# Running the scan's two pairs side by side, storing t by f in stretches of 32 row pairs, and adding the output during the scan

**Profile.** The page is one execution under the profiler, slowest core; times in us unless marked ns, Lnnn a source line. Parts: engine busy times, 40 slices in busy tenths (PEclk is TensorE's granted clock), DMA queues, the critical chain, the costliest instruction groups (busy, mean ns, idle before and its releaser), DMA issues.

```text
span 809.8 us, 14745 instructions
## 1 busy us (share of the span) xinstructions
PE 743.5 (92%) x3403; PEld 455.0 (56%) x3403; DVE 653.4 (81%) x1123; ACT 471.5 (58%) x811; POOL 148.9 (18%) x94
## 2 busy tenths in 40 slices
PE   7799999899999999999999999999999849999960
PEld 7798888788888733444444443444444316556530
DVE  5866999999952678888888888888888748888888
ACT  5326566345444576666666666565666426888860
POOL 0000000000000012322323232323223300009900
PEclk9989999999999999999999999999999958999995
DMA  9886665556666525544344444444444316007988
GB/s 382 270 323 160 162 163 155 133 143 164 165 160 163 146 79 152 148 127 149 133 143 130 144 131 145 135 143 136 141 141 133 105 47 278 1 0 269 418 337 350
DMA packets 66218, 137.77 MB, mean 170 GB/s; under 512 B 15632, under 2 KB 15760, under 8 KB 64912
## 3 DMA queue, kind: packets, MB, share of 16 engines
q1 hardware_dynamic: 66192, 137.48, 52.8%
HBM read 103.62 MB, written 33.82 MB: 170 GB/s over the span
## 4 chain that ended last, share of the span: by engine, by line
PE 67%; DVE 15%; issue 7%; SPq 4%; DMA 3%; ACT 2%; POOL 1%; DVEq 0%; ACTq 0%; POOLq 0%
PE bank_h L1106 16%; PE bank_h L1147 13%; PE bank_o L1162 13%; PE bank_h L1201 10%; PE bank_w L1155 7%; DVE arena L707 4%; DVE conv_acc L707 3%; PE bank_y L1137 3%; PE bank_t L1129 3%; SPq L355 2%; DVE bank_h L992 1%; PE bank_w L1075 1%; DVE arena L324 1%; DVE field L769 1%; DMA arena<-in_taps 1%
## 5 line engine op out<-in xcount | busy, mean ns | idle before, releaser
L1106 PE MATMUL bank_h<-field,arena 128*128 (+1 forms) x1024 | 224.2, 380 | 4.3 <-ACT arena L566 3.7
L1106 PEld LDWEIGHTS bank_h<-field,arena 128*128 128x128 f32 x1024 | 193.1, 189 | 34.5 <-issue 5.9
L511 POOL TENSOR_TENSOR arena<-t_var,half 128x8 f32<-128x8 f32 x64 | 105.2, 1643 | 546.4 <-DVE t_var L910 546.4
L620 ACT ACTIVATE arena<-bank_h,b_all 128x1024 f32<-128x1024 f32 x128 | 136.4, 1132 | 0.0
L1147 PE MATMUL bank_h<-y_t,w_c 64*128 64x512 f32 x512 | 127.3, 616 | 0.8 <-ACT arena L620 0.8
L563 ACT ACTIVATE field<-bank_h,dwb 128x256 f32 (+1 forms) x128 | 61.1, 477 | 111.9 <-PE bank_h L1106 111.9
L1162 PE MATMUL bank_o<-arena,w_s 128*64 128x512 f32 x512 | 124.0, 605 | 0.0
L634 ACT ACTIVATE arena<-bank_t 128x512 f32<-128x512 f32 x64 | 38.2, 597 | 132.5 <-DVE t_sum L926 132.5
L992 DVE SCALAR_TENSOR_TENSOR bank_h<-field,bn,bank_h 128x256 f32<-128x256 f32 (+1 forms) x228 | 94.5, 464 | 16.7 <-PE bank_h L1201 15.0
L1155 PE MATMUL bank_w<-arena,w_diag 128*128 128x512 f32 x128 | 76.5, 681 | 11.8 <-DVE arena L938 6.8
L959 DVE SCALAR_TENSOR_TENSOR arena<-bank_o,cols,arena 128x512 f32<-128x512 f32 x64 | 48.1, 751 | 39.8 <-PE bank_o L1162 39.8
(11 more groups left out here) (121 smaller groups left out, 840.5 us busy)
## 6 DMA issues: line engine op xcount, KB each, us to landing
arena<-in_taps SPq DMA_DIRECT2D x256, 137.0 KB, 2.9
arena<-in_x_blocks SPq DMA_DIRECT2D x64, 256.0 KB, 2.8
t_dram<-arena SPq DMA_DIRECT2D x64, 256.0 KB, 2.9
arena<-r_dram SPq DMA_DIRECT2D x128, 128.0 KB, 2.9
field<-in_xa SPq DMA_DIRECT2D x6, 2080.0 KB, 16.2
arena<-t_dram SPq DMA_DIRECT2D x24, 512.0 KB, 6.2
out<-arena SPq DMA_DIRECT2D x24, 512.0 KB, 4.1
field<-in_xa SPq DMA_DIRECT2D x4, 1040.0 KB, 8.0
```

What stands on the lines that cost most here:

```text
L511: pool.tensor_tensor(r, t_var[:, (k - 5) % 4, :].rearrange("p (t g) -> p t g", g=2), half[:].rearrange("p (t g) -> p t g", g=2), ALU.pow). ...
L620: nc.scalar.activation(hidden[:, kk % 2, q, :], bank_h[q][:], ACT.Gelu_apprx_tanh, bias=b1_all[:, q:q + 1]).then_inc(gelu_done, 1)
L1106: last = pe.matmul(conv_out[j], tap_ring[:, j, s * TAP_STEP:s * TAP_STEP + P], shifted(s)[:, 2 * m:2 * m + 2, c, 0:ROWS2], start=(s == 0), ...
```

**Old kernel.**

| what | value |
|---|---|
| time, median of 3 | 811.07 us |
| profiled execution, time and span | 811.61 us, 809.8 us |
| TensorE matmul busy | 743.5 us (92%) |
| VectorE busy | 653.4 us (81%) |
| ScalarE busy | 471.5 us (58%) |
| GpSimd busy | 148.9 us (18%) |
| granted TensorE clock, mean | 0.962 |
| DMA | 66,218 packets, 137.77 MB, mean 170 GB/s |

**Reference program.**

```python
def reference(x, ...):                       # x: (B=4, C=64, T=256, F=64) f32
    # 1. ConvNeXt-like block on channels-first data, residual
    v = (x - mean_c(x)) / sqrt(var_c(x) + 1e-6)
    y = conv_general_dilated(v, dw_w, padding=3, feature_group_count=C) + dw_b   # 7x7 depthwise
    y = layernorm_c(y) * ln_g + ln_b
    h = gelu_tanh(y @ w1.T + b1)             # 64 -> 256
    x = x + (h @ w2.T + b2) * ls             # 256 -> 64
    # 2. tokens t: (B, T*F, C); recurrent block, residual
    t = to_tokens(x)
    Wx = ((t - mean_c(t)) / sqrt(var_c(t) + 1e-5)) @ W.T
    Wx = (Wx - mean(Wx)) * rsqrt(var(Wx) + 1e-5) * gamma + beta     # batch norm over all tokens
    def step(yt, wx_t):
        yt = sigmoid(wx_t + yt @ V.T)
        return yt, yt
    _, ys = scan(step, zeros, Wx over the T*F tokens)
    return from_tokens(t + ys)
```

**Modification.** The four chains of the scan are now two pairs times two stretches of 32, all stepped in one round (10 warm steps and 32 others). t is no longer stored block by block: ScalarE copies it into a collecting buffer of two halves, 8 blocks (32 row pairs) each, and four DMAs store a full half by f, in runs of 32 elements. So a tile of t and of the output is one step k of all chains. GpSimd adds tile k when all four chains have made step k, and SyncE stores it; VectorE adds the last two tiles. The last four blocks get their factors without DRAM (GpSimd widens them, TensorE turns them), and the last W matmuls are ordered anew. To make room, rings of x, t and scaled y shrink (4 to 2, 8 to 2, 2 to 1), the squares of t stay in PSUM, the normalised t has one buffer of its own, and several small buffers move into the arena. x of a block is loaded one slot later.

```diff
-T_RING = 8
 R_COLS = 32
+C_BLOCKS = 8
+C_ROWS = C_BLOCKS * BT
+UNROLL = 2 * C_BLOCKS
...
-STREAMS = 4
+STREAMS = 2
...
+CHAINS = [(m, s) for m in range(NP) for s in range(STREAMS)]
...
-OUT_COLS = 1024
-OUT_TILES = NP * T * F // OUT_COLS
-OUT_RING = 11
-LATE_TILES = 8
+OUT_COLS = B * STREAMS * ROWS2
+OUT_TILES = STRETCH
+OUT_RING = 15
 LOAD_LAG = 2
-OUT_T2 = OUT_COLS // P
-TILE_BLOCKS = OUT_COLS // BLOCK
+VECTOR_TILES = 2
...
         r_dram = nc.dram_tensor("r_dram", [4, 2 * BT, P], F32).ap()
-        t_blocks = t_dram.rearrange("j p (h n) -> j h p n", n=BLOCK)
+        t_rows = t_dram.rearrange("k p (x s q) -> x s p k q", x=B, s=STREAMS)
         tap_windows = bass.AP(tensor=taps.tensor, offset=0, ap=[[2 * TAP_ROW, C], [TAP_ROW, 2], [2, F], [1, TAP_WIDTH]])
 
...
+        hidden = arena[:, 2 * BLOCK:10 * BLOCK].rearrange("p (k q n) -> p k q n", k=2, q=2)
+        t_norm = arena[:, 10 * BLOCK:11 * BLOCK]
+        t_tile = arena[:, 11 * BLOCK:17 * BLOCK].rearrange("p (k n) -> p k n", k=2)[:, :, 0:BLOCK]
+        r_wide = tiles_at(12, 2)
+        y_scaled = arena[:, 15 * BLOCK:16 * BLOCK]
+        r_direct = hidden[:, 0].rearrange("p q (h n) -> p (q h) n", n=BLOCK)
+        collected = arena[:, 16 * BLOCK:32 * BLOCK].rearrange("p (h x q) -> p h x q", h=2, q=C_ROWS)
...
@@ -254,25 +258,35 @@
         def block_cols(n):
             return n // PAIR_BLOCKS, (n % PAIR_BLOCKS) * BT
 
-        LAST = BLOCKS + 8
-        LOOP_FROM, LOOP_TO = 2 * T_RING, BLOCKS
+        LAST = BLOCKS + 6
+        DIRECT = BLOCKS - 4
+        AT_END = {66: [58], 67: [59, 60, 61], 68: [62], 69: [63]}
+        LOOP_FROM, LOOP_TO = UNROLL, BLOCKS
         AHEAD = 2
         LATE_SUM, LATE_VAR, LATE_ROOT, LATE_INVERSE = 2, 3, 4, 5
 
-        def wx_block(u):
-
-            return u - 8
...
-            for s in range(STREAMS):
-                body(s, 0)
-            with rolled(eng, 1, STRETCH, MAIN_STEP) as i:
+            for m, s in CHAINS:
+                body(m, s, 0)
+            with rolled(eng, 1, STRETCH - 1, MAIN_STEP) as i:
                 for k in range(MAIN_STEP):
-                    for s in range(STREAMS):
-                        body(s, i + k)
+                    for m, s in CHAINS:
+                        body(m, s, i + k)
+            for m, s in CHAINS:
+                body(m, s, STRETCH - 1)
 
         def square_at(n):
...
         states = field[:, 1:1 + B * REGION].rearrange("p (m x q) -> p m x q", m=NP, q=SLOT)
-        PAIR_TILES = OUT_TILES // NP
-        RING_TILES = OUT_TILES - LATE_TILES
-
-        def add_states(eng, tile, m, j):
-
-            at = tile.rearrange("p (n x t) -> p n x t", n=TILE_BLOCKS, t=BT)
-            y = states[:, m, :, bass.ds(j * OUT_T2, OUT_T2)].rearrange("p x (n t) -> p n x t", t=BT)
-            return eng.tensor_tensor(at, at, y, ALU.add)
+        steps_of = field[:, 1:1 + B * REGION].rearrange("p (x s k q) -> p k x s q", x=B, s=STREAMS, q=SLOT)
+
+        def add_states(eng, tile, k):
+
+            at = tile.rearrange("p (x s q) -> p x s q", x=B, s=STREAMS)
+            return eng.tensor_tensor(at, at, steps_of[:, k, :, :, 0:ROWS2], ALU.add)
+
+        def collect(n, k):
+
+            n = n if isinstance(n, int) else k
+            at = n % C_BLOCKS * BT
+            return collected[:, n // C_BLOCKS % 2, :, at:at + BT]
+
+        def by_row(ap):
+            return ap.rearrange("p (x t) -> p x t", t=BT)
 
         block = ctx.enter_context(nc.Block())
...
 
             sp.wait_ge(square_summed, 4 * B)
             def blocks(u, k):
-                n = u
-                if has(n):
-                    reused(sp, t_ready, n, 4)
-                    sp.dma_start(x_tile[:, k % 4, :], x_blocks[n]).then_inc(
-                        x_tile_in[k % 4], 16)
-                n = u - 4
-                if has(n):
-                    sp.wait_ge(t_ready, n + 1)
-                    kk = (k - 4) % T_RING
-                    sp.dma_start(t_blocks[n // TILE_BLOCKS, n % TILE_BLOCKS], t_tiles[kk]).then_inc(t_stored[kk], 16)
                 n = u - 6
-                if has(n):
+                if has(n) and not direct(n):
                     sp.wait_ge(r_turned, n + 1)
                     for j in range(P // R_COLS):
                         at = j * R_COLS
                         sp.dma_start(r_dram[(k - 6) % 4, :, at:at + R_COLS], r_turn[at:at + 2 * BT, k % 2, :]).then_inc(
                             r_out[k % 2], 16)
                 n = u - 7
-                if has(n):
+                if has(n) and not direct(n):
                     kk = (k - 7) % 4
-                    if not has(n + 1):
+                    if direct(n + 1):
                         sp.wait_ge(t_normed, n - 1)
                     sp.wait_ge(r_out[kk % 2], (n // 2) * 64 + 64)
                     for g in range(2):
                         sp.dma_start(r_wide[g * C:(g + 1) * C, kk % 2, :],
                                      r_dram[kk, g * BT:(g + 1) * BT, :].rearrange("t p -> (t p)").partition_broadcast(C)
                                      ).then_inc(r_in[kk % 2], 16)
+                n = u - 4
+                if has(n) and (k - 4) % C_BLOCKS == C_BLOCKS - 1:
+                    half = (k - 4) // C_BLOCKS % 2
+                    m, t2 = block_cols(n)
+                    sp.wait_ge(t_collected, n + 1)
+                    for e in range(2):
+                        for s in range(STREAMS):
+                            at = e * F + s * STRETCH
+                            sp.dma_start(t_rows[m * 2 + e, s, :, :, bass.ds(t2 - (C_ROWS - BT), C_ROWS)],
+                                         collected[:, half, at:at + STRETCH, :]).then_inc(t_stored[half], 16)
+                n = u - 1
+                if has(n):
+                    reused(sp, t_ready, n, 2)
+                    sp.dma_start(x_tile[:, (k - 1) % 2, :], x_blocks[n]).then_inc(x_tile_in[(k - 1) % 2], 16)
             slots(sp, blocks)
...
             def store_tile(j):
-                m = j // PAIR_TILES
-                sp.wait_ge(tile_sum[m], j - m * PAIR_TILES + 1)
+                if j < OUT_TILES - VECTOR_TILES:
+                    sp.wait_ge(tile_sum, j + 1)
+                else:
+                    sp.wait_ge(last_sum, j - (OUT_TILES - VECTOR_TILES) + 1)
                 sp.dma_start(out[j], out_tile[:, j % OUT_RING, :]).then_inc(tile_out[j % OUT_RING], 16)
 
...
-            for j in range(PAIR_TILES):
...
                 if j >= LOAD_LAG:
                     load_behind(j - LOAD_LAG)
-
-            sp.wait_ge(differ0, 1)
-            for k in range(LATE_TILES):
...
             for k in range(OUT_RING):
-                sp.wait_ge(tile_out[k], 16 * len(range(k, RING_TILES, OUT_RING)))
-            sp.wait_ge(late_out, 16 * LATE_TILES)
+                sp.wait_ge(tile_out[k], 16 * len(range(k, OUT_TILES, OUT_RING)))
...
                                        half[:].rearrange("p (t g) -> p t g", g=2), ALU.pow).then_inc(r_ready, 1)
+                    if direct(n):
+                        pool.wait_ge(r_ready, n + 1)
+                        if direct(n - 2):
+                            pool.wait_ge(r_spread, n - 2 - DIRECT + 1)
+                        pool.wait_ge(down_done, BLOCKS - 1)
+                        to = r_direct[:, n % 2, :].rearrange("p (t g c) -> p t g c", t=BT, g=2)
+                        pool.tensor_tensor(to, r.unsqueeze(3).to_broadcast([P, BT, 2, C]),
+                                           ones[:].rearrange("p (t g) -> p t g", g=2).unsqueeze(3).to_broadcast([P, BT, 2, C]),
+                                           ALU.mult).then_inc(r_widened, 1)
             pool.wait_ge(r_zeroed, 1)
             slots(pool, blocks)
 
...
-            for s in range(STREAMS):
-                pool.wait_ge(state_ready[s], COUNTS[s] + 1)
-            for j in range(PAIR_TILES):
+            for j in range(OUT_TILES - VECTOR_TILES):
                 pool.wait_ge(tile_in[j % OUT_RING], j // OUT_RING * 16 + 16)
-                add_states(pool, out_tile[:, j % OUT_RING, :], 0, j).then_inc(tile_sum[0], 1)
-            compare(pool, 0).then_inc(differ0, 1)
+                for lane, (m, s) in enumerate(CHAINS):
+                    pool.wait_ge(state_ready[lane], COUNTS[s] - (STRETCH - 1 - j))
+                add_states(pool, out_tile[:, j % OUT_RING, :], j).then_inc(tile_sum, 1)
 
             pool.wait_ge(flag_ready, 1)
...
-                    n = wx_block(u - 1)
-                    if has(n):
-                        m, t2 = block_cols(n)
-                        act.wait_ge(wx_seen, n + 1)
-                        keep_wx(bank_w, m, t2).then_inc(wx_kept, 1)
-
+                def keep_done(n):
+                    m, t2 = block_cols(n)
+                    act.wait_ge(wx_seen, n + 1)
+                    keep_wx(bank_w, m, t2).then_inc(wx_kept, 1)
+
+                n = u - 4
+                if has(n):
+                    act.wait_ge(t_ready, n + 1)
```

(151 more changed lines are left out.)

125 lines of the change are left out of this document (57 added, 68 removed).

**Forecast.** The prediction took TensorE's matmuls, 5.71 us a block, to pace the block loop. From 811 us, scan and tail (-40) and drain (-6) gave -46, store bursts +25: 790 us, range 762 to 850.

**After the run.** Change in run time: +5.3%.

The changed kernel takes 854.8 us (median of 4 runs, 853.97 to 856.24) against 811.27 us beside it. The ratio is 1.0534, with a 95% interval of 1.052 to 1.0547. The profiled execution spans 852.1 us, 42.3 us more than the 809.8 us before.

A forecast was written before the change was run, and what follows sets the result against it.

The forecast's parts named there:

- strongest case against itself: Block loop: packets at the full 20 ns make bursts 20 us; seven 13 us stalls outweigh 46 saved, 855 us; slower had 0.35.
- end of the loop: Drain of the block pipeline, where each factor makes a round trip of about 4 us through DRAM: 6 us saved.
- Scan and output: Scan and tail after the loop: 42 rounds instead of 52, adds on GpSimd during the scan; 100 us instead of 140, -40.
- How short packets behave: Block loop: factors wait behind bursts of 16,384 packets of 128 B on one queue, 3 to 13 us each, seven times.
- the short end: Block loop: stalls of about 3 to 4 us a burst, from a range of 3 to 13, adding 25 us.
- those 20 ns: Upper bound per packet, completions included, from three 1 KB stores in the drain with engines 0.03 busy for 1 us.
- 7 us of slack: Block loop: factors needed two blocks later can wait about 7 us behind a burst, taken off each burst.

**Why the prediction was wrong.**

The kernel was forecast at 790 us, faster, in a range of 762 to 850; it takes 854.8 us. The prediction had named 855 us as its strongest case against itself, outside its own range. That this case comes so near is luck: it took 20 ns a packet and seven stalls of 13 us, 91 us; measured were 14.2 ns and seven waits of 10 us, and what the stalls leave behind and an end of the loop that gained nothing made up the rest.

**The main cause.** t is stored after every eight blocks by four DMAs of 4,096 runs of 128 B each, one behind the other on the one queue that also brings the factors and x. While such a store drains, at 14.2 ns a packet on each of 16 engines, SyncE is held at its next issue for 3.0 to 4.0 us, about as long as the store's packets take the engines (3.6 us). Four of them and the load of x behind them take it about 15 us. The factors' next load is issued 18.4 us after the last instead of 5.7, and the product of t and factors waits 9.4 to 10.5 us, seven times: 69.6 us. With refilling and half the clock after each pause the loop is 79.9 us longer. With 4 KB runs and the loop otherwise as changed (t then lies by block, so the output is not the reference's), the kernel took 777.6 us. With the 128 B runs kept but one store in each of four slots, it took 791.9 us; with those stores issued by ScalarE (the last half's by SyncE), 779.6 us. So it is neither the bytes nor the number of packets as such, but a queue held longer than its free time and its lead. Four stores at once on another queue were not tried, so how much of the 75 us the queue alone would give back is open.

**Scan and output: right.** 140 us were to become 100, by 42 rounds in place of 52 and adds on GpSimd during the scan; they became 99.4. The scan itself took 91.9 us instead of 114.5, and what follows it 7.6 us instead of 25.6.

**How short packets behave: the mechanism was right, its size was the step that failed.** The prediction let the factors wait behind a burst of short packets on the one queue. It bounded a packet by 10 to 20 ns, a burst by 10 to 20 us and a stall by 3 to 13 us, seven times. It then called the short end likelier, "since completions are in those 20 ns", and put 25 us into the sum. The trace counts 48 packets, not 24, in the 1 us behind the 20 ns, which makes 11 ns each; so the short end had some reason, but engines that are 0.03 busy are not a burst. Measured in the burst were 14.2 ns, some 15 us of SyncE held, and waits of 9.4 to 10.5 us: by the prediction's own subtraction of 7 us of slack, the middle of the burst's range already gives 8 us a stall, or 56 us. With 80 in place of 25, the sum is 811 - 46 + 80 = 845 us, and the 9 us by which the end of the loop missed its term make it 854. The choice of the end, not the mechanism, turned the sign.

**What a stall leaves behind was not counted.** TensorE was idle for 9.2 us in the burst that was looked at closely, and the granted clock then stands at 0.50, the lower of its two levels, so that the W matmuls take 2.08 us in place of 1.06. Loop loss less waits is 79.9 - 69.6 = 10.3 us, that is 1.5 us a burst; the refilling of the pipeline is in it.

The Trainium skill says that the clock gate lowers TensorE's clock when it idles (TensorE: Matmul & The Clock Gate, "Part 1: The HAM clock gate"). The trace agrees: the granted clock had fallen to 0.50 by the end of those 9.2 us.

**The end of the loop: wrong.** The stretch from the last t to the scan was to give 6 us, since the last four blocks' factors no longer pass DRAM; it took 3.0 us more (31.2 against 28.2). The W matmuls of three earlier blocks now stand ahead of the turn of the last block, two of them at half the clock (2.07 and 2.05 us where the third took 1.10), and GpSimd waits 10.5 us for that block's variance. With 4 KB runs the stretch was 29.8 us with the new end and, in one run, 29.6 us with the old one: there the direct path saved nothing. What makes up the rest was not tried.

**The slack was smaller, and it is there once.** The prediction took 7 us of slack off each burst. In the burst at 384 us SyncE was held for 15.3 us (384.14 to 399.46) and the product waited 10.5 us, so 4.8 us were absorbed: SyncE's free 2.9 us of a slot and the factors' lead of about 2 us. The free time comes again with each slot, the lead does not until SyncE has caught up. With the stores two and two in two slots the kernel still took 839.0 us, where 780 to 800 us had been expected from 7 us of slack in every slot.

The Trainium skill has a fixed cost of each packet in the DMA engine, which weighs on short descriptors to and from HBM (DMA: Bandwidth & Descriptors, "Why small descriptors are slow (HBM only)"). The trace agrees in kind, though it does not show where in the engine the time goes: 128 B at 14.2 ns is 9 B/ns an engine, while 397 GB/s over 16 engines is 24.8 B/ns.

The Trainium skill also says that a DMA engine takes turns between the queues that have work, packet by packet (DMA: Bandwidth & Descriptors, "Queues, rings and completion order"). That is consistent with the stores on ScalarE's queue: from 330 to 640 us the waits for the factors were 60.0 us in the changed kernel, 19.7 us with one store per slot on SyncE, and 0.7 us with the same stores on ScalarE. The experiment cannot show by itself that turns are taken packet by packet.

**What to carry to other kernels.**

Price a scattered store by its packets and by what it holds: take the ns of one packet from a row, multiply it out to the length of the burst, and compare that with the free time of the issuing engine per slot plus a lead that is there once, not with a slack counted anew each time. Loads that the loop waits for belong on a queue without such stores ahead of them, and the stores one per slot; here both together, with the same packets, are worth 75 us, and spreading the stores alone 63 us. And when a term's range crosses the break-even, do not take its kind end without a row for it.

**What the runs showed that was not expected.**

- A store of 4,096 runs is issued in 0.4 to 0.6 us, but the next DMA of the same engine, another store or the load of x, is held for 3.0 to 4.0 us if it comes right behind. The cost shows on the issue behind it (x, 0.37 to 3.99 us).
- ScalarE as issuer is held the same way: 3.4 to 3.6 us a store once two stand in a row, and 0.42 us when its queue was empty.
- A change of queue can win in the loop and lose the same at the end (with one store per slot, moving all of them from SyncE to ScalarE made the loop 11.2 us shorter and the end 11.3 us longer), so that the total alone would have named the wrong theory.
